# Own tiles and banks for the last feed-forward tiles, TensorE transposes, evenly spread expert blocks and a later add-up in a two-layer recurrent kernel

## The edit

- The last three feed-forward tiles (t = 14, 15, 16) get their own tiles for `s`, the residual, the normalised rows and (the last two) the SiLU output. The down products of the last two go to banks 0, 1 and 4, 5, which the gate and up products have left, and all of their inputs are loaded while tile 16 is worked on.
- The normalised rows of the last four tiles are transposed by TensorE with an identity matrix and copied by VectorE, and no longer loaded transposed from HBM. Steps 0 and 1 of layer 1 and the router's products are put between these transposes.
- Expert weights 0, 1 and 2 are loaded behind the transposes.
- The 39 expert blocks are spread evenly over steps 10 to 36, and no longer in pairs over steps 9 to 28.
- The gathered results of four tiles are added up in steps 38 and 39, three behind the loop, nine within the tail; 11 of 16 gathers are issued ahead of the residual additions and the others between them. Before, 14 tiles were added up in steps 30 to 39.

```diff
+    s_x = [alloc("T", "s_x%d" % i, (128, D)) for i in range(3)]
+    r_x = [alloc("T", "r_x%d" % i, (128, D)) for i in range(3)]
+    b_x = [alloc("T", "b_x%d" % i, (128, D), BF16) for i in range(3)]
+    g_x = [alloc("T", "g_x%d" % i, (128, D)) for i in range(2)]
+    free_group("T")
...
+    TL = NT - 3
+    TRT = NT - 4
+
+    def s_tile(t):
+        return s_b[t % 2] if t < TL else s_x[t - TL]
+
+    def r_tile(t):
+        return xr if t < TL else r_x[t - TL]
+
+    def b_tile(t):
+        return xb1[t % 2] if t < TL else b_x[t - TL]
+
+    def g_tile(t):
+        return g_t if t < NT - 2 else g_x[t - NT + 2]
+
+    def d_bank(t):
+        return {NT - 2: 0, NT - 1: 4}[t] if t >= NT - 2 else 6
+
...
-    S0 = 9
+    S0 = 10
+    S1 = 37
+    SG = 38
 
     def blocks_at(s):
-        return [b for b in (2 * (s - S0), 2 * (s - S0) + 1) if 0 <= b < NBLK]
-
-    S1 = 30
+        lo, hi = (min(max(k - S0, 0), S1 - S0) * NBLK // (S1 - S0) for k in (s, s + 1))
+        return list(range(lo, hi))
 
     def combos_at(s):
-        return [T for T in range(NTM) if S1 + 3 * T // 4 == s]
+        return [T for T in range(4) if SG + T // 2 == s]
 
     def o_stored(e, n):
...
-        def xn1_load(t):
-            e.wait_ge(sm("xn1_st%d" % (t % 2)), 16 * (t // 2 + 1))
-            e.dma_start_transpose(seg(xn1T, TP, 128 * t, 128),
-                                  blocks(xn1_d[128 * t:128 * (t + 1), :])).then_inc(sm("xn1T_tx%d" % ((t + 3) // 4)), 16)
+        def last_load(t):
+            e.dma_start(out=s_tile(t)[:], in_=s_scr[128 * t:128 * (t + 1), :]).then_inc(sm("tx_ld"), 16)
+            e.dma_start(out=r_tile(t)[:], in_=pin["xin"][128 * t:128 * (t + 1), :]).then_inc(sm("tx_ld"), 16)
...
+            if (kind, a, b) == ("H", NT - 1, 0):
+                e.wait_ge(sm("gu_mm"), 6 * NT)
+                for t in range(TL, NT):
+                    last_load(t)
...
         group_load(0)
         group_load(1)
-        x1_store(NT - 4)
-        s_next(NT - 4)
         zT_store(NT - 5)
         group_load(2)
-        xr_load(NT - 2)
-        x1_store(NT - 3)
-        s_next(NT - 3)
-        xr_load(NT - 1)
-        xn1_load(NT - 4)
         group_load(3)
-        x1_store(NT - 2)
-        xn1_load(NT - 3)
-        x1_store(NT - 1)
-        xn1_load(NT - 2)
-        xn1_load(NT - 1)
-        e.wait_ge(sm("bc_ld"), 32)
+        for t in range(NT - 4, NT):
+            x1_store(t)
+        e.wait_ge(sm("c_ld"), 80)
 
         def oT_load(c):
             o_stored(e, 4 * (c + 1))
...
-            if s == S1 - 1:
+            if s == S1:
                 e.wait_ge(sm("e_mm"), 2 * NBLK)
                 e.wait_ge(sm("wo_c"), 16 * 4)
                 e.dma_start(out=wo1_sb[:], in_=wo1_d[:]).then_inc(sm("wo1_ld"), 16)
-                for c in range(5):
+                for c in range(KC - 1):
                     oT_load(c)
-            if s in (31, 36):
-                oT_load((s - 1) // 5 - 1)
         o_store(NG - 1)
         oT_load(KC - 1)
...
         def d_out(t):
             for n in range(2):
                 e.wait_ge(sm("d_mm"), 3 * (t + 1))
-                wt(e, "x1_mul", t)
-                e.activation(out=g_t[:, 512 * n:512 * (n + 1)], in_=pp[6 + n][:], func=AF.Silu).then_inc(sm("g_full"), 1)
+                if t < NT - 2:
+                    wt(e, "x1_mul", t)
+                e.activation(out=g_tile(t)[:, 512 * n:512 * (n + 1)], in_=pp[d_bank(t) + n][:],
+                             func=AF.Silu).then_inc(sm("g_full"), 1)
...
+            if i == NU - 1:
+                d_out(NT - 3)
...
+        def tr_out(t):
+            for n in range(2):
+                e.wait_ge(sm("tr_mm"), 2 * (t - TRT) + n + 1)
+                e.tensor_copy(out=seg(xn1T, TP, 128 * t, 128)[:, 4 * n:4 * (n + 1), :],
+                              in_=blocks(pp[6 + n][:, :])).then_inc(sm("tr_ev"), 1)
+
         unit_round(NU - 1)
-        ln1_finish(NT - 4)
-        for t in range(NT - 3, NT):
+        for t in range(TRT, NT):
             ln1_stats(t)
             ln1_finish(t)
+            if t > TRT:
+                tr_out(t - 1)
+        tr_out(NT - 1)
...
+        combine(4)
+        combine(5)
         e.wait_ge(sm("rms_mm"), 4 * KC)
         e.tensor_scalar(out=rmsv[:], in0=pp[3][:, 0:NTM], scalar1=0.25 / D, scalar2=1e-5, op0=ALU.mult,
                         op1=ALU.add).then_inc(sm("rms_ms"), 1)
+        combine(6)
         e.wait_ge(sm("rms_sd"), 1)
         e.reciprocal(out=rmsv[:], in_=rmsv[:]).then_inc(sm("rms_ms"), 1)
         e.wait_ge(sm("rms_ms"), 2)
         for T in range(NTM):
+            if T + 7 < NTM:
+                combine(T + 7)
             e.wait_ge(sm("mo_silu"), T + 1)
             for n in range(2):
                 dst = mo[:, D * T + 512 * n:D * T + 512 * (n + 1)]
...
         def x1_out(t):
-            sb = s_b[t % 2]
+            sb = s_tile(t)
             e.wait_ge(sm("g_full"), 2 * (t + 1))
-            e.wait_ge(sm("s_ld%d" % (t % 2)), 16 * (t // 2 + 1))
-            e.tensor_tensor(out=sb[:], in0=sb[:], in1=g_t[:], op=ALU.mult).then_inc(sm("x1_mul"), 1)
+            if t < TL:
+                e.wait_ge(sm("s_ld%d" % (t % 2)), 16 * (t // 2 + 1))
+            else:
+                e.wait_ge(sm("tx_ld"), 96)
+            e.tensor_tensor(out=sb[:], in0=sb[:], in1=g_tile(t)[:], op=ALU.mult).then_inc(sm("x1_mul"), 1)
             e.wait_ge(sm("x1_mul"), t + 1)
-            e.wait_ge(sm("xr_ld"), 16 * (t + 1))
-            e.tensor_tensor(out=sb[:], in0=sb[:], in1=xr[:], op=ALU.add).then_inc(sm("x1_full"), 1)
+            if t < TL:
+                e.wait_ge(sm("xr_ld"), 16 * (t + 1))
...
+            if (kind, a, b) == ("H", NT - 1, 1):
+                x1_out(NT - 3)
...
-        x1_out(NT - 3)
         e.wait_ge(sm("we_c"), 16 * 4 * NEXP)
         x1_out(NT - 2)
-        for g in range(3):
-            e.wait_ge(sm("xn1T_tx%d" % g), 16)
-        for c in range(3):
-            wec_load(c)
-        x1_out(NT - 1)
-
         e.wait_ge(sm("d_mm"), 3 * NT)
         for x in (umat, omat):
...
+        x1_out(NT - 1)
+        for g in range(4):
+            e.wait_ge(sm("xn1T_tx%d" % g), 16)
         xrow_load(0)
         wec_load(5)
...
+        e.wait_ge(sm("tr_ev"), 8)
+        for c in (0, 1, 2):
+            wec_load(c)
...
+        NG0 = 11
+        for T in range(NG0):
+            gather(T)
         for T in range(NTM):
             at_ = mo[:, D * T:D * (T + 1)]
             e.wait_ge(sm("y_mul"), 2 * (T + 1))
             e.wait_ge(sm("xd_ld%d" % (T % 4)), 16 * (T // 4 + 1))
             e.tensor_tensor(out=at_, in0=at_, in1=x1r[T % 4][:], op=ALU.add).then_inc(sm("y_full"), 1)
+            if T + NG0 < NTM:
+                gather(T + NG0)
 
 
...
-            if j == 0:
+            if j == 0 and t < NT - 2:
                 wt(e, "g_full", 2 * t)
+            if j == 0 and t == NT - 2:
+                e.wait_ge(sm("h_mul"), 6 * NT - 2)
+            if j == 0 and t == NT - 1:
+                e.wait_ge(sm("h_mul"), 6 * NT)
             o, w = HB[j]
             for k in range(o // 128, (o + w) // 128):
                 for n in range(2):
-                    ins = e.matmul(pp[6 + n][:], hqT[t % HR][:, 128 * k:128 * (k + 1)],
+                    ins = e.matmul(pp[d_bank(t) + n][:], hqT[t % HR][:, 128 * k:128 * (k + 1)],
...
-        for j in range(3):
-            down(NT - 2, j)
-        e.wait_ge(sm("h_mul"), 6 * NT)
-        z_late(NT - 6)
-        down(NT - 1, 0)
-        down(NT - 1, 1)
-        z_late(NT - 5)
-        down(NT - 1, 2)
+        for t in (NT - 2, NT - 1):
+            for j in range(3):
+                down(t, j)
+
+        def tr(t):
+            e.wait_ge(sm("xn1_full"), t + 1)
+            for n in range(2):
+                if t == TRT:
+                    e.wait_ge(sm("g_full"), 2 * (NT - 2))
+                else:
+                    e.wait_ge(sm("tr_ev"), 2 * (t - TRT - 1) + n + 1)
+                for c in range(4 * n, 4 * n + 4):
+                    ins = e.matmul(pp[6 + n][:, 128 * (c % 4):128 * (c % 4 + 1)], b_tile(t)[:, 128 * c:128 * (c + 1)],
+                                   ident[:], start=True, stop=True)
+                ins.then_inc(sm("tr_mm"), 1)
 
         def l1_mm(k, which):
             if k >= NG:
                 return
...
+        z_late(NT - 6)
+        z_late(NT - 5)
+        tr(NT - 4)
+        l1_mm(0, ((0, "i"), (1, "f")))
+        tr(NT - 3)
+        z_late(NT - 4)
+        tr(NT - 2)
+        z_late(NT - 3)
+        l1_mm(1, ((0, "i"), (1, "f")))
+        tr(NT - 1)
+        z_late(NT - 2)
+        l1_mm(1, ((2, "g"),))
+        z_late(NT - 1)
+        for s in range(-1, NG):
             l1_mm(s + 3, ((0, "i"), (1, "f")))
             rms_mm(s - 1)
```

More of the change, by code:

```diff
@@ L119, in build_program @@
     wg1_sb = alloc("all", "wg1_sb", (128, KC * NEXP), BF16)
-    onesr = alloc("all", "onesr", (1, 128), BF16)
-    bgr = alloc("all", "bgr", (1, NEXP), BF16)
+    ident = alloc("all", "ident", (128, 128), BF16)
```

(106 more changed lines are left out.)

22 lines of the change are left out of this document (10 added, 12 removed).

## The program it belongs to

```python
# layer 0
xn = _layernorm(x)
s = _L0_attn_ref(xn, ...)                       # projections, normalised, low-rank scores
g = _silu(_L0_ffn_ref(xn, w_gate, w_up, w_down))  # fp4 quantised and dequantised, 1024 -> 2816 -> 1024
x = x + s * g
# layer 1
xn = _layernorm(x)
s = _L1_attn_ref(xn, ...)   # i, f, g = xn @ Wi, Wf, Wg; causal conv of 4 taps on i and f;
                            # h = f * h + i along the rows; rms norm; * silu(g); @ Wo
g = _silu(_L1_ffn_ref(xn, We, be, Wg, bg))
x = x + s * g

def _L1_ffn_ref(x, We, be, Wg, bg):             # 8 experts, the best two of each row
    gates = softmax(x_flat @ Wg + bg)
    topk_gates, topk_idx = top_k(gates, 2)
    topk_gates = topk_gates / sum(topk_gates)
    expert_out = einsum('nd,edo->neo', x_flat, We) + be
    return sum(take(expert_out, topk_idx) * topk_gates)
```

## The kernel as it stood

| | before |
|---|---|
| time, median of 3 runs | 1900.2 us (1895.01 to 1907.38) |
| the profiled execution, span of its slowest core (5) | 1902.9 us |
| spans of the eight cores | 1871.1 to 1902.9 us |
| PE (TensorE matmul) busy | 1220.2 us, 64 % |
| DVE (VectorE) busy | 1329.8 us, 70 % |
| ACT (ScalarE) busy | 645.0 us, 34 % |
| POOL (GpSimd) busy | 498.6 us, 26 % |
| DMA moved | 311.89 MB, mean 164 GB/s |

### Its profile

One profiled execution on the slowest core, in us unless ns is written; L12 is line 12 of the kernel. 1 busy time (PEld: TensorE's weight loads), 2 busy tenths in 40 slices (PEclk: granted clock), 3 DMA queues, 4 the chain that ended last, 5 costly groups with the idle time before them and its releaser, 6 DMA issues.

```text
span 1902.9 us, 22218 instructions; the slowest of 8 cores (1871.1 to 1902.9 us)
## 1 busy us (share of the span) xinstructions
PE 1220.2 (64%) x5795; PEld 552.6 (29%) x5795; DVE 1329.8 (70%) x1820; ACT 645.0 (34%) x1051; POOL 498.6 (26%) x338
## 2 busy tenths in 40 slices
PE   1144536365453678998898999533388988983348
PEld 0012212122121233444344444211134443441113
DVE  6789888999994585988888888513674454455653
ACT  2123232332332222343333333322344444454540
POOL 2212222222221122334434343330700000002225
PEclk9977777777776788999999999866689999996669
DMA  9666999999995495687853534588455454465457
GB/s 189 162 132 169 219 222 203 211 224 217 225 191 118 100 157 103 91 144 137 153 126 93 132 92 102 165 266 265 193 155 129 122 139 126 120 193 208 142 166 258
DMA packets 345150, 311.89 MB, mean 164 GB/s; under 512 B 274348, under 2 KB 282940, under 8 KB 343684
## 3 DMA queue, kind: packets, MB, share of 16 engines
q1 hardware_dynamic: 318388, 211.87, 48.0%
q0 software_dynamic: 15408, 78.15, 18.8%
q10 hardware_dynamic: 11232, 20.45, 3.3%
HBM read 197.25 MB, written 108.27 MB: 161 GB/s over the span
## 4 chain that ended last, share of the span: by engine, by line
PE 30%; DVE 27%; issue 17%; SPq 10%; DMA 9%; ACT 3%; POOL 1%; another core or an unknown queue 1%; DVEq 1%; ACTq 0%; POOLq 0%
PE pp L1486 7%; DVE ubuf L887 6%; DVE uam L872 5%; PE pp L1440 5%; PE pp L1360 5%; PE pp L1362 5%; PE pp L1377 3%; PE pp L1518 3%; SPq L470 2%; DVE uam L878 2%; DMA ubuf<-wu_nat 2%; DVE usc L875 2%; DMA ubuf<-wg_nat 2%; SPq L328 2%; SPq L341 2%
## 5 line engine op out<-in xcount | busy, mean ns | idle before, releaser
L1159 POOL TENSOR_TENSOR ubig<-ubig,usc 128x1024 bf16<-128x1024 bf16 (+1 forms) x136 | 253.7, 1865 | 774.5 <-DVE ubig L890 774.5
L1360 PE MATMUL pp<-wgT,xqT 128*128 128x512 bf16 (+1 forms) x816 | 304.7, 381 | 77.2 <-DVE ubuf L867 47.2
L1362 PE MATMUL pp<-wuT,xqT 128*128 128x512 bf16 (+1 forms) x816 | 303.1, 380 | 0.0
L550 ACT ACTIVATE ubig<-ubuf 128x1024 bf16<-128x1024 f32 (+1 forms) x136 | 138.2, 1016 | 446.9 <-DVE ubuf L880 381.3
L1440 PE MATMUL pp<-xn1T,wim 128*128 128x512 bf16 (+1 forms) x896 | 212.8, 397 | 110.4 <-ACT slg L744 104.1
L1288 PE MATMUL pp<-bias,sel 65*128 65x512 bf16 x102 | 45.7, 448 | 312.2 <-DMA xnT<-xnbf 217.9
L872 DVE TENSOR_REDUCE uam<-ubuf 128x64 f32<-128x1024 f32 (+1 forms) x136 | 158.6, 1166 | 67.5 <-ACT ubuf L641 22.2
L1377 PE MATMUL pp<-wdT,hqT 128*128 128x512 bf16 x748 | 177.8, 392 | 39.8 <-ACT g_t L657 23.0
L890 DVE SCALAR_TENSOR_TENSOR ubig<-ubig,ubuf 128x1024 bf16<-128x1024 bf16 (+1 forms) x136 | 177.2, 1303 | 15.2 <-DVE ubuf L887 1.4
L880 DVE TENSOR_TENSOR ubuf<-ubuf,uam 128x1024 f32<-128x1024 f32 (+1 forms) x136 | 171.4, 1261 | 14.2
L887 DVE SCALAR_TENSOR_TENSOR ubuf<-ubig,ubuf 128x1024 f32<-128x1024 bf16 (+1 forms) x136 | 169.2, 1244 | 7.9 <-ACT ubig L550 7.9
(11 more groups left out here) (185 smaller groups left out, 1794.4 us busy)
## 6 DMA issues: line engine op xcount, KB each, us to landing
ys_d<-ysh ACTq DMA_DIRECT2D x78, 256.0 KB, 3.3
xbuf<-xin SPq DMA_DIRECT2D x34, 512.0 KB, 4.8
weE_d<-WeE POOLq DMA_DIRECT2D x32, 512.0 KB, 7.8
wec<-weE_d POOLq DMA_DIRECT2D x8, 2048.0 KB, 16.4
ubuf<-wg_nat SPq DMA_DIRECT2D x22, 512.0 KB, 3.6
ubuf<-wu_nat SPq DMA_DIRECT2D x22, 512.0 KB, 5.5
xs_d<-wq_sb SPq DMA_DIRECT2D x13, 768.0 KB, 8.7
s_scr<-s_t SPq DMA_DIRECT2D x17, 512.0 KB, 7.2
```

The source lines that it names most:

```text
L550: e.activation(out=ubig[i % R][:, 0:width(i)], in_=ubuf[i % R][:, 0:width(i)], func=AF.Abs, scale=BIGK).then_inc(sm("u_big"), 1)
L1159: e.tensor_tensor(out=out, in0=out, in1=each16(usc[r], nb), op=ALU.mult).then_inc(sm("u_full"), 1)
L1360: e.matmul(pp[2 * (s % 3)][:, 0:n], lhs, wgT[:, IFF * k + o:IFF * k + o + n], start=(k == 0), stop=(k == KC - 1))
L1362: ins = e.matmul(pp[2 * (s % 3) + 1][:, 0:n], lhs, wuT[:, IFF * k + o:IFF * k + o + n], start=(k == 0), stop=(k == KC - 1))
```

## Measured

Change in run time: -2.7%.

| | before | after |
|---|---|---|
| time, median (range) | 1900.2 us (1895.01 to 1907.38), 5 runs | 1853.22 us (1838.16 to 1854.82), 5 runs |
| ratio | | 0.973, 95 % interval 0.969 to 0.977 |
| the profiled execution, its slowest core | 1902.9 us (core 5) | 1836.4 us (core 4) |
| spans of the eight cores | 1871.1 to 1902.9 us | 1817.6 to 1836.4 us |

The kernel became 2.7 % faster, 47 us. The profiled execution after was the shortest of the five; in the others the slowest core needed 1850 to 1853 us. A steadier measure is the median of the eight core spans of one execution: 1828.0 to 1834.0 us in all five, where that of the kernel before lay at 1878 to 1892 us in the executions next to the experiments (median 1882). The difference is 50 us, or 0.973 again.

What follows compares the result with a forecast made beforehand. The prediction took TensorE to bound the expert stage and DMA what follows: experts from 1360 us, 330 us long, end near 1690, plus 130 us of transfers and 8 for the last store, gives 1828 us, likely 1795 to 1868.

Steps and rivals of the forecast that it cites:

- The waits for the SiLU (23.0 us) and for the transposed rows (52.1 us) go, routing starts near 1245: Before routing: own banks, own tiles and TensorE transposes mostly remove both TensorE waits; routing starts near 1245 us instead of 1311.
- Experts at 1360 instead of 1421: Start of the expert stage: about 110 us after the router's inputs, as before, with one plain step more done ahead.
- Weights moved behind the transposes give some of it back: Between routing and experts: 16 MB of expert weights, which flowed during the wait, move behind the transposes and compete with the scatter.
- The expert stage takes 330 us: Expert stage, TensorE the limit: 39 blocks over 27 steps, 297 us of matmul time, 330 us with 10 % idle.
- What is left behind takes 130 + 8 us, limited by DMA volume: After the experts: some 40 MB at 302 to 317 GB/s take 130 us, plus 8 us for the last store.
- As before the experts end near 1690, but three steps are left, not eleven: End of the expert stage: near 1690 us (1695 before), with three steps left instead of eleven at 12 us.
- The sum: Whole kernel: 1690 + 130 + 8 for the last store = 1828 us, against 1902.9.
- The way to a slower kernel: Bunched weight loads hold experts to 1421, ending 1751; tail at 244 GB/s takes 164 us: 1923 us. Slower by over 1 %: 0.03.

## Afterwards

### Why the prediction came out as it did

The main cause of the measured 47 us is that the experts begin earlier. With the expert blocks back in pairs and the add-up back in its old place, but own tiles, own banks and TensorE transposes kept, the kernel took 1858.25 us, 0.979 of the kernel before; with the spread and the late add-up alone it took 1899.82 us, 0.999; with both 1853.22 us, 0.973. Own tiles and banks without the other two edits gave 0.986 (0.973 to 0.999). In the median core of the profiled executions the end moved from 1882.7 to 1848.2 us with the earlier start alone, 35 us, and to 1830.8 with all of the change, another 17.

- "The waits for the SiLU (23.0 us) and for the transposed rows (52.1 us) go, routing starts near 1245": right. The router's last product began at 1242.6 us on the slowest core, for 1311.0 before, and the rank product of the median core at 1246.5 us for 1306.6. Own tiles and banks alone brought 32 us of the 60, the transposes 28.
- "Experts at 1360 instead of 1421": this is the step that was off in size, though 1360 itself was met (1358.5 in the median core, 1363.1 in the slowest). The 1421 was read too late: on core 5, the slowest of the profiled execution before, the first expert product began at 1413.1 us, and in the median core at 1395.8. There the start moved by 37 us, for 60 us of earlier routing.
- "Weights moved behind the transposes give some of it back": right in direction, with a second cause that the prediction did not have. From the rank product to the first expert the median core needed 112.5 us instead of 89.4. Nine of these 23 us lie ahead of the first scatter, which started 24.5 us after the rank product instead of 15.2: it had waited for the routing indices, and now waits for the normalised rows to reach HBM and come back. The 32 scatters took as long as before (48.4 and 48.6 us). The other 14 us lie behind them (39.3 for 25.3), where the load of the last expert weights, 17 to 21 us, ended the wait on six of eight cores. In the stretch from rank product to first expert a core now moves 31 to 33 MB at 275 to 292 GB/s, where it moved 19 to 20 MB at 200 to 223. This fits the weights, but no run moved them alone, and of the eight loads of 2 MB each only four had been issued while TensorE waited before, not all 16 MB.
- "The expert stage takes 330 us": 338.9, with a sum that does not add up. 247.18 us and 7.5 steps of 5.4 us make 288 us and not 297, and 320 us with 10 % idle. TensorE's busy time came out near that 288 (292.5 of 340 us, clock 0.93), so it stays the limit; but the idle share went from 10 to 14 %, 47.5 us and not 32. The slip in the sum hid half of it, which is luck.
- "What is left behind takes 130 + 8 us, limited by DMA volume": 134.2 us, so the number was right and the reason only half. With 6.3 MB of residual loads left out it still took 127.9 us, though volume would have given 21 us less; with 6.3 MB of gathers left out it took 114.7. What counts is what waits for a transfer: the gathers hold up the last store and load of the scan's output before the first `Wo` product (53.1 us, 43.5 without them), and only four of them fit in their buffers after it. The two runs differ in place and in kind, plain loads against gathers by index, and no run separates the two.
- "As before the experts end near 1690, but three steps are left, not eleven": true of the slowest core (1692.5 before, 1701.2 after). Alone it gains next to nothing, though: the short end of 134 us for 208 is paid with 58 us among the experts and, without the earlier routing, 9 us of later start. On top of the earlier start it is worth 17 us in the median core and 5 us of the time, 1858.25 to 1853.22, or 0.6 % by the ratios.
- The sum was 1828 us, measured were 1853.22. The profiled execution ended at 1836.4, 8 us above the sum: 3 from the first expert (1363.1), 8 from the stage (338), and 3 back from the end (135). The other 17 us are the difference between this execution, whose slowest core lies 6 us above its median core, and the other four, where it lies 17 to 24 us above. A forecast from one core's rows has no term for it.
- The way to a slower kernel, weights bunched behind the transposes and a tail at 244 GB/s, came true only in part: 23 us of the 60 were given back, by the weights and by the rows' own trip, and the tail ran at 295 to 312 GB/s.

The slowest core lies 4 to 13 us above the median with the blocks in pairs and the new start, and 13 to 38 us with the spread alone. In the one profile of the latter the difference arises before the experts: two cores needed 136 us from the rank product to the first expert instead of 93 to 109, with TensorE standing still for 44.8 and 59.0 us without a wait that the profile shows. Why it stood, and whether the other executions did the same, stays open.

How much the transposes are worth depends on what follows. With the spread they were worth 15 us at the end of cores 0 to 3 (1842.3 us with transposing loads, 1827.4 without). With the blocks in pairs they brought routing 26 us forward on these cores and the end not at all (1848.2 with transposing loads, 1851.0 without), one execution each.

The alternative that the change uses is one that the Trainium skill names ("DMA: Bandwidth & Descriptors", section "Alternative transpose paths": TensorE from SBUF to PSUM, with an identity in SBUF, useful for data already on the chip). The trace agrees, with its prices: eight 128x128 products in 0.61 to 1.01 us and two copies by VectorE for each tile, against a median of 15.1 us from issue to landing for a tile's transposing load in the kernel before.

### What to carry to other kernels

Take a serial round trip out of a stage's end first, then look at who else needs it and at what used to run beside the wait: here 60 us of earlier routing became 37 us of earlier experts, because the scatter still needed the rows back from HBM (9 us) and because the stretch up to the experts then had 32 MB to move instead of 19. Spreading work evenly over a loop gains only where the steps that it fills were idle and the work at the end is not merely pressed together; price it as one stage longer against the other shorter (58 + 9 against 75 us), and measure it alone. When a stretch is full of transfers, ask which of them its chain waits for: 6.3 MB taken out were worth 6 us in one place and 20 in another. And forecast from the median core with the distance of the slowest as a term of its own.

### What the runs showed of the hardware

- With eight cores gathering, loading and storing at once, a gather of 0.5 MB took a median of 12.2 to 14.0 us from issue to landing (4.7 to 6.0 in the kernel before, where they were spread out; 9.5 to 9.9 with twelve of them left out).
- A DMA share of 1.00 went with 286 GB/s while routing ended and with 320 to 330 GB/s in 20 us windows of the tail; the share alone does not tell how much is moved.
- The clock granted to TensorE fell to 0.50 in the 20 us windows in which it was idle or nearly so (1720:1740 and 1740:1760 us) and was 0.97 in the next (1760:1780), busy 19.45 of 20 us.
- In the profile of the spread alone, TensorE, VectorE and ScalarE of core 4 were busy 4.60, 10.71 and 3.58 of 46 us (1345:1391 us) while the DMA share was 0.58 and GpSimd worked on; core 0 had 30.78, 40.21 and 24.34 us in the same window at a share of 0.70. A core can lose 40 us in one execution without a wait in its profile to name.
